# Layer norm whose transposed tiles are copied out two tiles later by two engines, with the norm weight folded into the projection weights

## The edit

The layer norm's loop on every engine is two steps longer. At step i VectorE copies `f` 0 to 7 and ScalarE `f` 8 to 15 of tile i-2 from PSUM into `h`, without the norm weight. The copies into `xplace` (the old `x0_all`) are gone: the first Hadamard step now reads `h`, in 32 pieces of 512 columns over four PSUM banks instead of 16 of 1024 over two. The norm weight is multiplied into the first LoRA matrix and into each of the 24 projection weight tiles by GpSimd, in place, after the tile has landed; TensorE waits for that multiplication instead of the load. The projection units of the layer norm move one or two steps back, x's first tile is loaded ahead of the constants, and VectorE prepares the signs (`suh`, `sudp_n`, `wscup_su`) at step 4 instead of before step 0.

```diff
--- before.py
+++ after.py
@@ -95,14 +95,15 @@
             after.setdefault(i, []).append(len(units))
             units.append(x)
 
-    put(4, ("s1", 0, 0, 0))
-    put(5, ("k", 0, 0, 0))
+    put(5, ("s1", 0, 0, 0), ("k", 0, 0, 0))
     put(6, ("k", 0, 1, 0))
-    put(7, ("v", 0, 0, 0), ("v", 0, 1, 0), ("s1", 0, 1, 0))
-    put(8, ("k", 0, 0, 1), ("k", 0, 1, 1))
-    put(9, ("v", 0, 2, 0), ("v", 0, 3, 0))
-    put(10, ("q", 0, 0, 0), ("q", 0, 1, 0))
-    put(11, ("s1", 0, 2, 0), ("k", 0, 0, 2), ("k", 0, 1, 2), ("v", 0, 4, 0), ("v", 0, 5, 0),
+    put(7, ("v", 0, 0, 0))
+    put(8, ("v", 0, 1, 0))
+    put(9, ("s1", 0, 1, 0), ("k", 0, 0, 1))
+    put(10, ("k", 0, 1, 1))
+    put(11, ("v", 0, 2, 0), ("v", 0, 3, 0))
+    put(12, ("q", 0, 0, 0), ("q", 0, 1, 0))
+    put(13, ("s1", 0, 2, 0), ("k", 0, 0, 2), ("k", 0, 1, 2), ("v", 0, 4, 0), ("v", 0, 5, 0),
         ("q", 0, 0, 1), ("q", 0, 1, 1))
     for g in range(1, 8):
         units += [("k", g, hh, s) for hh in range(2) for s in range(3)]
...
@@ -364,9 +365,16 @@
             CNT[u] = seen[kd]
             seen[kd] += 1
         NU0 = NU - 112
-        FWAFTER = {IDX[u]: fs for u, fs in (
-            (("k", 0, 0, 2), (0, 1, 2)), (("k", 0, 1, 2), (3, 4, 5)), (("v", 0, 4, 0), (6, 7, 8)),
-            (("v", 0, 5, 0), (9, 10, 11)), (("q", 0, 0, 1), (12, 13)), (("q", 0, 1, 1), (14, 15)))}
+
+        FWAFTER, e = {}, 0
+        for u, cnt in zip(AFTER[12] + AFTER[13], (4, 4, 2, 4, 4, 4, 4, 3, 3)):
+            FWAFTER[u] = range(e, e + cnt)
+            e += cnt
+        FWBANK = (3, 6, 4, 7)
+
+        def fw_done(f):
+
+            return (16 + f) // 2 + 1
 
         def unit_tile(u):
             kind, g, a, b = u
@@ -421,18 +429,18 @@
 
 
         def prog_sync(sy):
-            sy.dma_start(out=vecs_s, in_=vecs_d).then_inc(d_const, 16)
-            sy.dma_start(out=xstage[0], in_=xs_d[0:128, :]).then_inc(d_x[0], 16)
-            sy.dma_start(out=h128_s, in_=h128_d).then_inc(d_const, 16)
-            sy.dma_start(out=identb_s, in_=identb_d).then_inc(d_const, 16)
-            sy.dma_start(out=identf_s, in_=identf_d).then_inc(d_const, 16)
-            sy.dma_start(out=onesf_s, in_=onesf_d).then_inc(d_const, 16)
-            for i in range(1, NTILE):
+            for i in range(NTILE):
                 if i >= 3:
                     sy.wait_ge(v_bn, 4 * (i - 2))
                     sy.wait_ge(a_xn, i - 2)
                 sy.dma_start(out=xstage[i % 3], in_=xs_d[i * 128:(i + 1) * 128, :]).then_inc(d_x[i % 3], 16)
+                if i == 0:
+                    sy.dma_start(out=vecs_s, in_=vecs_d).then_inc(d_vec, 16)
+                    sy.dma_start(out=identb_s, in_=identb_d).then_inc(d_const, 16)
                 if i == 2:
+                    sy.dma_start(out=identf_s, in_=identf_d).then_inc(d_const, 16)
+                    sy.dma_start(out=onesf_s, in_=onesf_d).then_inc(d_const, 16)
+                    sy.dma_start(out=h128_s, in_=h128_d).then_inc(d_const, 16)
                     sy.dma_start(out=cos_s, in_=ropes_d[:, 0:1536]).then_inc(d_rope, 16)
                     sy.dma_start(out=sin_s, in_=ropes_d[:, 1536:3072]).then_inc(d_rope, 16)
             sy.wait_ge(t_tr, NTILE)
@@ -489,22 +497,42 @@
             for n in range(3):
                 gp.dma_start(out=lb_s[32 * n:32 * n + 16, :],
                              in_=loraB_d[:, n * 2048:(n + 1) * 2048]).then_inc(d_lb, 16)
-            for n, w in enumerate(WL):
-                kind, g = w
-                if n == 0:
-                    gp.wait_ge(d_x[0], 16)
-                if n == 1:
-                    gp.wait_ge(d_x[1], 32)
-                if n == 2:
-                    gp.wait_ge(d_x[0], 48)
-                if n == 3:
-                    gp.wait_ge(a_xn, NTILE)
+
+            def load(n):
+                kind, g = WL[n]
                 if n >= 4:
                     free, cnt = consumed(WL[n - 4])
                     gp.wait_ge(free, cnt)
                 width = 3584 if kind == "o" else 4096
                 gp.dma_start(out=wslot(n % 4, 0, width),
                              in_=WSRC[kind][g * 128:(g + 1) * 128, :]).then_inc(d_w[n % 4], 16)
+
+            def scale(n):
+
+                gp.wait_ge(d_w[n % 4], 16 * (n // 4 + 1))
+                w = wslot(n % 4, 0, 4096).rearrange("p (f c) -> p f c", f=16)
+                gp.tensor_tensor(w, w, normw_v.unsqueeze(2).to_broadcast([128, 16, 256]), op=ALU.mult).then_inc(g_w, 1)
+
+            gp.wait_ge(d_x[0], 16)
+            load(0)
+            gp.wait_ge(d_vec, 16)
+            gp.wait_ge(d_la, 32)
+            la = loraA_s.rearrange("p (f c) -> p f c", f=16)
+            gp.tensor_tensor(la, la, normw_v.unsqueeze(2).to_broadcast([128, 16, 96]), op=ALU.mult).then_inc(g_la, 1)
+            gp.wait_ge(d_x[0], 32)
+            load(1)
+            scale(0)
+            gp.wait_ge(d_x[2], 32)
+            load(2)
+            scale(1)
+            scale(2)
+            gp.wait_ge(a_xn, NTILE)
+            for n in range(3, 24):
+                load(n)
+                scale(n)
+            for n in range(24, len(WL)):
+                w = WL[n]
+                load(n)
                 if w == ("o", 3):
                     gp.wait_ge(t_av, 112)
                     gp.dma_start(out=lbo_s[0:16, :], in_=loraB_d[:, 6144:8192]).then_inc(d_lbo, 16)
@@ -515,7 +543,10 @@
             def weights(w):
 
                 n = WN[w]
-                t.wait_ge(d_w[n % 4], 16 * (n // 4 + 1))
+                if n < 24:
+                    t.wait_ge(g_w, n + 1)
+                else:
+                    t.wait_ge(d_w[n % 4], 16 * (n // 4 + 1))
                 return n % 4
 
             def bank_free(n):
@@ -541,8 +572,9 @@
                 if part == 0:
                     bank_free(n)
                 if kind == "s1":
-                    t.wait_ge(d_la, 32)
-                    t.wait_ge(v_hev, 8 * a + 8)
+                    t.wait_ge(g_la, 1)
+                    t.wait_ge(v_hev, 4 * a + 4)
+                    t.wait_ge(a_hev, 4 * a + 4)
                     for f in range(16):
                         mm = t.matmul(bank(bk)[0:96, :], loraA_s[:, f * 96:(f + 1) * 96],
                                       h_tile(f, a * 512, 512), start=(f == 0), stop=(f == 15))
@@ -551,7 +583,9 @@
                 s = WN[kind, g] % 4
                 if part == 0:
                     weights((kind, g))
-                    t.wait_ge(v_hev, 8 * (b + (kind == "q")) + 8 if kind != "v" else 4 * a + 4)
+                    last = 4 * (b + (kind == "q")) + 4 if kind != "v" else 2 * a + 2
+                    t.wait_ge(v_hev, last)
+                    t.wait_ge(a_hev, last)
                 if kind == "v":
                     lo, hi = 34 * part // parts, 34 * (part + 1) // parts
                     for e in range(lo, hi):
@@ -590,7 +624,7 @@
                 if i >= 1:
                     t.wait_ge(a_exp, i)
                 else:
-                    t.wait_ge(a_fw, 8)
+                    t.wait_ge(a_fw, 16)
                 q = q_buf(g, hh, qt * 128, 128)
                 t.matmul(pS[:, 0:512], q, k_buf(g, hh, qt * 128, 512), start=True, stop=True)
                 t.matmul(pS[:, 512:640], q, k_buf(g, hh, qt * 128 + 512, 128),
@@ -615,7 +649,7 @@
                 if i % 4 == 0 and j >= 2:
                     t.wait_ge(a_ao, j - 1)
                 elif i == 0:
-                    t.wait_ge(v_fw, 8)
+                    t.wait_ge(v_fw, 16)
                 for c in range(5):
                     mm = t.matmul(bank(6 + j % 2, lo, lo + 128), v_buf(g, qt + c, hh * 128, 128),
                                   atbuf[i % 2][:, c * 128:(c + 1) * 128], start=(c == 0), stop=(c == 4))
@@ -658,18 +692,19 @@
                 if hi == 16:
                     mm.then_inc(t_s1o, 1)
 
-            t.wait_ge(d_const, 80)
-            for i in range(NTILE):
-                t.wait_ge(a_xn, i + 1)
-                if i >= 2:
-                    t.wait_ge(v_hev, 2 * i - 2)
-                if i >= 6:
-                    t.wait_ge(a_x0, 2 * i - 10)
-                for f in range(16):
-                    tr = t.transpose(lnp[i % 2][:, f * 128:(f + 1) * 128], xn_buf(i)[:, f * 128:(f + 1) * 128],
-                                     identb_s)
-                tr.then_inc(t_tr, 1)
-                if i % 4 == 3:
+            for i in range(NTILE + 2):
+                if i < NTILE:
+                    t.wait_ge(a_xn, i + 1)
+                    if i == 0:
+                        t.wait_ge(d_const, 64)
+                    if i >= 2:
+                        t.wait_ge(v_hev, i - 1)
+                        t.wait_ge(a_hev, i - 1)
+                    for f in range(16):
+                        tr = t.transpose(lnp[i % 2][:, f * 128:(f + 1) * 128],
+                                         xn_buf(i)[:, f * 128:(f + 1) * 128], identb_s)
+                    tr.then_inc(t_tr, 1)
+                if i < NTILE and i % 4 == 3:
 
                     if i > 3:
```

(107 more changed lines are left out.)

## What the kernel has to compute

```python
xn = _layernorm(x)                       # mean and variance, eps 1e-5, no weight
# attention
h = xn * rsqrt(mean(xn * xn) + 1e-6) * norm_w
Q = h @ wq.T + h @ qA.T @ qB.T / 16      # K, V likewise; Q and K get rotary embedding
attn = softmax(Q @ K.T / sqrt(128) + window_mask)
a = (attn @ V) @ wo.T + lora(oA, oB)
# feed-forward
f = fwht(xn * SU_ug) / 64
z = silu((f @ W_gate.T) * s_g) * (f @ W_up.T * s_u)
f = (fwht(z * SU_dp) / 64) @ W_down.T * s_d
out = x + (xn + a) + f
```

## The kernel as it stood

| | before |
|---|---|
| time, median of 3 | 2255.42 us |
| profiled execution, time | 2252.64 us |
| profiled execution, span of its slowest core | 2251.1 us |
| TensorE busy, whole span | 2154.9 us (96%) |
| VectorE busy | 843.0 us (37%) |
| ScalarE busy | 573.6 us (25%) |
| GpSimd busy | 71.8 us (3%) |
| 0 to 60 us: TensorE, VectorE, DMA share | 15.8 us, 37.8 us, 0.85 |
| 60 to 120 us: TensorE, VectorE, DMA share | 48.5 us, 41.0 us, 0.27 |
| 120 to 180 us: TensorE, VectorE, DMA share | 47.5 us, 24.7 us, 0.40 |
| 200 to 400 us: TensorE, VectorE, GpSimd | 200.0 us, 132.0 us, 4.2 us |

### One profiled run, no edit

How to read it: one execution, slowest core, us unless ns; L and a number is a source line. 1 busy time by engine, 2 the same in 40 slices (tenths; PEclk the granted TensorE clock), 3 DMA queues, 4 the chain that set the end, 5 groups by cost and what they waited for, 6 DMA issues and landing times.

```text
span 2251.1 us, 32357 instructions; the slowest of 8 cores (2238.1 to 2251.1 us)
## 1 busy us (share of the span) xinstructions
PE 2154.9 (96%) x11672; PEld 1066.2 (47%) x11672; DVE 843.0 (37%) x1619; ACT 573.6 (25%) x939; POOL 71.8 (3%) x139
## 2 busy tenths in 40 slices
PE   2879999999999999999999999999999799999999
PEld 1535566556656533444444444444444344444444
DVE  6647774554454421112141214431422493010101
ACT  2545555555556500111111111111111100000000
POOL 0000000000000000000000000000000000000000
PEclk9999999999999989999999999999999899999999
DMA  8332243222123666333333333333333533636461
GB/s 223 103 68 42 39 119 65 44 38 41 37 53 86 147 172 146 74 75 75 75 75 75 75 75 75 75 76 75 76 75 75 111 77 84 140 90 136 92 137 52
DMA packets 40599, 195.29 MB, mean 87 GB/s; under 512 B 4800, under 2 KB 5312, under 8 KB 23296
## 3 DMA queue, kind: packets, MB, share of 16 engines
q0 software_dynamic: 18992, 134.95, 32.5%
q1 hardware_dynamic: 21456, 58.29, 7.9%
HBM read 307.18 MB, written 20.97 MB: 146 GB/s over the span
## 4 chain that ended last, share of the span: by engine, by line
PE 94%; DVE 2%; ACT 1%; issue 1%; DMA 1%; SPq 0%; DVEq 0%; ACTq 0%
PE pU L765 20%; PE pL L765 13%; PE pU L577 12%; PE pU L562 7%; PE pM L765 6%; PE pU L785 6%; PE pU L637 4%; PE pN L785 4%; PE pL L785 4%; PE pM L785 2%; PE pU L796 2%; PE pL L595 2%; PE pN L620 2%; PE pM L606 2%; PE pN L796 1%
## 5 line engine op out<-in xcount | busy, mean ns | idle before, releaser
L765 PE MATMUL pU<-rx,rw 128*128 128x512 bf16 x2064 | 457.8, 380 | 4.1 <-DMA rx<-x1scr 4.1
L765 PEld LDWEIGHTS pU<-rx,rw 128*128 128x128 bf16 x2064 | 202.2, 98 | 249.2 <-issue 7.1
L577 PE MATMUL pU<-big,rw 128*128 128x512 bf16 x1280 | 311.7, 379 | 0.0
L765 PE MATMUL pL<-rx,rw 128*128 128x512 bf16 x1360 | 303.8, 379 | 0.0
L964 DVE SCALAR_TENSOR_TENSOR big<-pU,wscup_su,gring 128x512 bf16<-128x512 f32 x86 | 64.6, 751 | 443.0 <-ACT gring L1092 425.9
L765 PEld LDWEIGHTS pL<-rx,rw 128*128 128x128 bf16 x1360 | 133.1, 98 | 160.5
L562 PE MATMUL pU<-rw,big 128*128 128x256 bf16 x1536 | 199.1, 274 | 0.0
L903 DVE CUSTOM_DVE_ANT_0 pL<-pL,rx 128x640 f32<-128x640 f32 x128 | 106.5, 832 | 172.4 <-PE pL L596 172.4
L577 PEld LDWEIGHTS pU<-big,rw 128*128 128x128 bf16 x1280 | 116.2, 98 | 109.8 <-issue 1.4
L785 PE MATMUL pU<-rw,big 128*128 128x512 bf16 x552 | 150.2, 381 | 16.1 <-DVE big L954 16.1
L562 PEld LDWEIGHTS pU<-rw,big 128*128 128x128 bf16 x1536 | 141.5, 98 | 25.6 <-issue 0.6
(11 more groups left out here) (161 smaller groups left out, 1956.0 us busy)
## 6 DMA issues: line engine op xcount, KB each, us to landing
rw<-wupT POOLq DMA_DIRECT2D x32, 1024.0 KB, 8.9
rw<-wgT POOLq DMA_DIRECT2D x32, 1024.0 KB, 10.4
rw<-wdT POOLq DMA_DIRECT2D x32, 1024.0 KB, 8.8
big<-xs SPq DMA_DIRECT2D x8, 1024.0 KB, 5.9
rw<-wkT POOLq DMA_DIRECT2D x8, 1024.0 KB, 8.4
rw<-wvT POOLq DMA_DIRECT2D x8, 1024.0 KB, 8.4
rw<-wqT POOLq DMA_DIRECT2D x8, 1024.0 KB, 8.5
big<-xs SPq DMA_DIRECT2D x16, 512.0 KB, 20.2
```

Of the source, the lines that this page charges most:

```text
L577: t.matmul(bank(bk), wslot(s, f * 256 + a * 128, f * 256 + a * 128 + 128), h_tile(f, hc, 512), start=(f == 0), stop=False)
L765: mm = t.matmul(bank(r % 6), wslot(s, c0, c0 + 128), x1_tile(f, half * 512, 512), start=(f == 0), stop=(f == 15))
```

## A guess before measuring

TensorE is busy throughout from 200 us, so only the layer norm, ending near 178 us, could get shorter. 2255 us less 20 gained there plus 8 for GpSimd-VectorE exclusion gave 2243 us, range 2222 to 2325.

## Measured

Slower: a run takes 2.3% more time than it did.

The changed kernel is slower: ratio to the kernel before 1.023, 95% interval 1.0205 to 1.0254, that is about 52 us on 2253.98 us. (The plain median of its runs, 2340.1 us, holds two slow runs, in which the cores of one die show a lower granted clock; the ratio leaves such runs out.) The profiled run took 2305.2 us. The span of its slowest core is 2303.3 us, against 2251.1 us.

A forecast was written before the change was run, and what follows sets the result against it.

The forecast's parts named there:

- 20 us gained in the layer norm: Layer norm before attention: with evacuation out of the tile's chain, most of TensorE's 24 idle us go, 20 us expected.
- 8 us lost to contention between GpSimd and VectorE in attention: Attention: about 8 us of the exclusion between GpSimd and VectorE, expected in the likeliest case.
- a tile at 5.7 us: Layer norm: by VectorE's load of statistics, 1.2 us copy and small operations, a tile takes about 5.7 us, from 7.6.
- the transfers of x hardly allow less than 5.7 us a tile: Layer norm: loading x hardly lets a tile take less than about 5.7 us.
- The 24 us in which TensorE is idle between 60 and 180 us: Layer norm: TensorE is idle for 24 us between 60 and 180 us, and most of that can go.
- A multiplication takes 10 us: GpSimd's multiplication of a 4096-column weight tile: at least 4.8 us, assumed 10 us; alone it holds nothing up.
- Exclusion of VectorE by GpSimd: Attention: both reading SBUF exclude each other, rope multiplication waits up to 10 us; 84 us lost, three chances in ten.
- TensorE's lead: Attention: work TensorE has ahead covers about 4 us of each wait of up to 10 us.
- Only the 14 tiles that fall among q and k units: Attention: 14 weights have their multiplication among q and k units, each losing 6 us at full strength.

## Review

### Why the prediction was wrong

The main cause of the measured 52 us: each of the GpSimd multiplications, 7.0 us long, keeps VectorE out of the instructions that read two SBUF operands and of the bf16 scaling in SBUF until it ends (a 0.68 us instruction lasts up to 7.25 us), and TensorE, which has work ahead for only a few microseconds, then waits for VectorE. Put alone into the kernel before, the 21 multiplications from the fourth tile on cost it 2.26% (2302.8 us of span instead of 2251.1 us). Left out of the changed kernel, they give 2252.4 us. Cut into sixteen instructions of 256 columns, with more GpSimd time in sum (253 us instead of 169 us), they leave 2256.6 us. Without any multiplication the span is 2241.0 us. So the rest of the change gains 10 us, the 21 multiplications cost 51 us, and the first LoRA matrix with the first three tiles costs 11 us, 8 of them ahead of attention.

The prediction was 2243 us: 20 us gained in the layer norm, 8 us lost to contention between GpSimd and VectorE in attention. The step that failed is the second: 8 us were put for a wait that measured 58.5 us. The first was twice too large, and its gain was then lost again to multiplications.

1. *The layer norm gains 20 us: wrong in size.* The changed kernel begins attention at 176.8 us instead of 178.0 us. With no multiplication on GpSimd at all it begins at 167.7 us. So the layer norm's new form is worth 10 us, not 20, and the multiplications ate 9 us of that (8 us of them those of the first LoRA matrix and the first three tiles: with only these left in, attention began at 175.6 us). I had put a tile at 5.7 us by VectorE's load, with 1.2 us for the copy. VectorE's load is not the limit: the copy takes 0.63 us, and without the multiplications a tile with nothing else between takes 4.0 us. What limits is, first, x: VectorE waits for x's transfers at tiles 0 to 3 and once more at tile 6, with the DMA engines' share at 0.96 in the first 60 us (0.85 before), and an earlier start by 8.6 us has shrunk to 0.6 us by tile 3. Behind that, VectorE's order ties most tiles to a projection unit that TensorE must first finish, so that from tile 6 to 11 a tile takes 9.4 us instead of 10.8 us. The prediction's remark that the transfers of x hardly allow less than 5.7 us a tile named the bound and did not apply it. The 24 us in which TensorE is idle between 60 and 180 us were read rightly, but not all of them were to be had: without multiplications 14 us are still idle there.

2. *A multiplication takes 10 us: nearly.* It takes 7.0 us, between the lower bound of 4.8 us and the assumed 10 us. The Trainium skill, "GPSIMD Engine Reference", section "3.1 Elementwise — side-by-side cycle accounting", gives 2.6 cycles an element at 1.2 GHz for two fp32 inputs, by which 4096 columns would be 8.9 us, an estimate; the bf16 tile with a broadcast factor measured 7.0 us, and the measurement decides.

3. *Exclusion of VectorE by GpSimd: the mechanism was named and given too little weight.* The prediction had it as the strongest way to slower, 84 us at full strength (14 multiplications, 6 us each) with three chances in ten, and the sum took 8 us for it, a size that no mechanism in it gave. It costs 58.5 us in the attention stretch, where 19 multiplications start. TensorE's idle time is about 44 us of that, and about 15 us are its work at a lower granted clock (0.92 between 176.8 and 400 us instead of 1.00, where it also idles most), a term that the prediction did not have; the split is an estimate, since 72 matmul records are missing. The prediction let TensorE's lead, the work that it can do before it needs VectorE's next result, cover 4 us of each wait. Late in the stretch that is about right: at 525 us VectorE's instruction takes 4.8 us longer and the items fall 1.4 us behind. Early it is not: the first seven multiplications cost 6.1 us each, as much as the waits themselves, while VectorE also has the additions of the Hadamard transform to do. The other twelve cost 1.3 us each. So the sum at full strength, 84 us, was too large by about 25 us, and the 8 us too small by 50.

4. *Only the 14 tiles that fall among q and k units: partly wrong.* 13 multiplications fall among such units within attention and cost 44 us. 6 fall among the units of v. The first two of these meet an addition of the Hadamard transform, which takes 7.5 us instead of 0.68 us, and cost 7 us each. The four later ones hold up the scaling of the bf16 probabilities (3.89 us instead of 0.39 us at 417 us) and cost nothing.

5. *The rule behind the exclusion.* The Trainium skill, "SBUF — State Buffer", section "Who interferes with whom", states that the port pair which VectorE and GpSimd share is held for a whole instruction, that a VectorE instruction with two SBUF inputs contends with a GpSimd instruction that reads SBUF, and that one with at most one SBUF input outside the 2-port modes does not. The trace agrees on all three: 0.68 us becomes 7.25 us for two SBUF inputs; the product of a PSUM and an SBUF operand stays at 692 ns in the median and 693 ns at most over 80 instances; the mask instruction stays at 833 ns at most. With the rule taken as the likeliest case the forecast would have been on the slower side.

### What to carry to other kernels

Before giving GpSimd an elementwise instruction in SBUF, list what VectorE does in the same stretch: each instruction with two SBUF operands, and each bf16 or fp32 scaling from SBUF to SBUF, can be held up for the whole length of GpSimd's. If VectorE's results feed a busy TensorE, the loss each time is at most about that length, and less by what TensorE has ahead and VectorE has to spare: here 6.1 us of 7.0 where VectorE was busy for three quarters of the time, and 1.3 us where it was busy for half of it. If the work must be on GpSimd, cut it into short instructions: sixteen pieces instead of one turned 58.5 us of loss into 11.7 us, for half again as much GpSimd time. And when an evacuation is taken out of a chain, ask next what the loads allow: of 20 us expected 10 were there.

### What the runs showed of the hardware that I had not expected

- The wait for GpSimd stands in the profile as a longer VectorE instruction (681 ns at the median, 7250 ns at most), with no idle time before it. A mean that has doubled (1420 ns) with the median in place is the sign of it.
- A bf16 scaling by a scalar per row, 128x640 from SBUF to SBUF, is held up like the two-operand instructions (7.02 us at most, 0.386 us at the median), and so is an fp32 one of 128x64 (5.93 us instead of 0.19 us). Statistics of an SBUF tile are not (four start at 35.71 us and take 2.47 us, although a multiplication begins at 36.72 us; they take 2.47 us elsewhere too).
- The exclusion goes by instruction, and seems to work both ways: with pieces of 0.61 us, VectorE's rope multiplication lasts 1.17 us at most, and a piece 1.10 us at most. The GpSimd multiplication that began at 318.00 us, 0.15 us after a VectorE addition of two SBUF inputs, took 7.42 us instead of 7.01 us.
- A GpSimd multiplication of 256 columns takes 0.609 us and one of 4096 columns 7.012 us, so a column costs 1.67 ns and an instruction about 0.18 us on top.
